# Cross-attention scores as two 64-row matmuls per pair, running maxima as 128-row matmuls, two query projections moved into the first two attention steps

**Profile.** How to read it: one execution, slowest core, us unless ns; L and a number is a source line. 1 busy time by engine, 2 the same in 40 slices (tenths; PEclk the granted TensorE clock), 3 DMA queues, 4 the chain that set the end, 5 groups by cost and what they waited for, 6 DMA issues and landing times.

```text
span 570.4 us, 8806 instructions; the slowest of 8 cores (565.7 to 570.4 us)
## 1 busy us (share of the span) xinstructions
PE 514.2 (90%) x3209; PEld 350.9 (62%) x3209; DVE 336.5 (59%) x605; ACT 290.4 (51%) x470; POOL 147.2 (26%) x176
## 2 busy tenths in 40 slices
PE   4979888798898866999999999999999998999992
PEld 4857666577666645555556555555556443898881
DVE  3743364443476672897777878878787500533346
ACT  4302555435344120458776677767777697422222
POOL 1411958866565427111001001010000000000003
PEclk9989999799998996999999999999999999999997
DMA  8771564574762616946448182662611140222201
GB/s 233 180 222 35 155 181 124 153 144 110 120 205 85 106 56 127 94 116 120 90 85 133 57 128 60 119 116 67 121 57 56 39 123 0 78 72 56 55 2 60
DMA packets 35080, 59.02 MB, mean 103 GB/s; under 512 B 9929, under 2 KB 20874, under 8 KB 35034
## 3 DMA queue, kind: packets, MB, share of 16 engines
q1 hardware_dynamic: 29418, 48.18, 39.2%
q10 hardware_dynamic: 5616, 10.23, 6.6%
HBM read 49.10 MB, written 9.19 MB: 102 GB/s over the span
## 4 chain that ended last, share of the span: by engine, by line
PE 51%; DVE 4%; DMA 3%; issue 1%; ACT 1%; POOL 0%; ACTq 0%; DVEq 0%; POOLq 0%
PE c_ps_st L1731 12%; PE c_ps_pv L1745 11%; PE c_ps_mx L120 10%; DMA low_scratch<-c_size_col 3%; PE f_ps_u L1201 2%; PE f_ps_y L1221 2%; PE f_ps_u L1202 2%; PE f_ps_y L1224 2%; PE f_ps_g L1202 2%; PE f_ps_g L1201 2%; PE c_ps_mx L125 2%; PE c_ps_mx L72 1%; PE c_ps_mx L74 1%; DVE c_pmax L1861 1%; PE c_ps_mx L73 1%
## 5 line engine op out<-in xcount | busy, mean ns | idle before, releaser
L1830 ACT ACTIVATE c_prob<-c_ps_st 120x800 f32<-120x800 f32 (+1 forms) x192 | 156.6, 838 | 80.5 <-PE c_ps_st L1731 77.0
L1861 DVE TENSOR_REDUCE c_pmax<-c_ps_mx 128x1 f32<-128x480 f32 (+1 forms) x252 | 150.7, 651 | 33.2 <-PE c_ps_mx L120 32.7
L1745 PE MATMUL c_ps_pv<-c_prob,vaug 120*17 120x400 f32 (+1 forms) x768 | 83.2, 505 | 2.3 <-issue 2.3
L981 POOL TENSOR_TENSOR e_cx_l<-e_cx_f,e_cx_h 128x480 fp32r<-128x480 f32 (+1 forms) x48 | 61.2, 1284 | 26.8 <-ACT e_cx_h L752 25.8
L1731 PE MATMUL c_ps_st<-c_qst,kst 128*120 128x400 f32 (+1 forms) x144 | 40.8, 374 | 0.2
L1731 PE MATMUL c_ps_st<-qst,kst 128*120 128x400 f32 (+1 forms) x144 | 40.5, 362 | 0.0
L1731 PEld LDWEIGHTS c_ps_st<-c_qst,kst 128*120 128x120 f32 (+1 forms) x144 | 22.4, 182 | 26.5 <-issue 12.6
L1989 POOL CAST gate_h<-c_stage 128x512 fp32r<-128x512 int32 x12 | 7.3, 612 | 117.8 <-DMA c_stage<-gate 117.8
L120 PE MATMUL c_ps_mx<-kst,c_qst 96*128 96x480 f32 (+3 forms) x108 | 37.5, 399 | 0.1
L1731 PEld LDWEIGHTS c_ps_st<-qst,kst 128*120 128x120 f32 (+1 forms) x144 | 24.2, 182 | 18.0 <-issue 15.3
L752 ACT CAST e_cx_h<-e_cx_f 128x480 fp32r<-128x480 f32 (+1 forms) x36 | 21.4, 599 | 26.0 <-PE e_ps_v L634 26.0
(11 more groups left out here) (223 smaller groups left out, 1073.0 us busy)
## 6 DMA issues: line engine op xcount, KB each, us to landing
e_cx_f<-ctxT SPq DMA_DIRECT2D x32, 240.0 KB, 4.2
kst<-kparts_scratch SPq DMA_DIRECT2D x36, 180.5 KB, 6.4
e_cx_f<-ctxT SPq DMA_DIRECT2D x16, 242.0 KB, 3.9
f_stage<-down SPq DMA_DIRECT2D x14, 256.0 KB, 2.9
c_stage<-gate ACTq DMA_DIRECT2D x13, 256.0 KB, 3.2
c_stage<-up ACTq DMA_DIRECT2D x13, 256.0 KB, 2.9
c_stage<-down ACTq DMA_DIRECT2D x13, 256.0 KB, 2.9
e_stage<-wqkv SPq DMA_DIRECT2D x6, 512.0 KB, 5.9
```

The lines of the kernel that those rows point to most:

```text
L981: nc.gpsimd.tensor_tensor(cx_l[:, n % CX, 0:w], cx_f[:, n % CF, 0:w], cx_h[:, n % CX, 0:w].bitcast(F32), ALU.subtract).then_inc(cx_split, 1)
L1745: done = nc.tensor.matmul(ps_pv[32 * c:32 * c + VW, 0:REP * SEQ], vaug[0:KTN[k], b, k, GROUPS * part + c, :], prob[0:KTN[k], s % 2, c, :], ...
L1830: nc.scalar.activation(prob[0:KTN[k], s % 2, 2 * pair:2 * pair + 2, :], ps_st[0:KTN[k], pair, :, 0:REP * SEQ], ACT.Exp).then_inc(exp_done[ ...
L1861: nc.vector.reduce_max(out, scores, AX.X).then_inc(mx_read, 1)
```

**Timings so far.**

| What | Value |
|---|---|
| Profiled execution, its own time | 572.19 us |
| Span of the slowest core | 570.4 us |
| TensorE busy over the span | 514.2 us (90%) |
| VectorE and ScalarE busy over the span | 336.5 us (59%), 290.4 us (51%) |
| 340 to 380 us: TensorE, VectorE, ScalarE busy | 40.00, 31.31, 28.99 us |
| Granted TensorE clock, 340 to 380 us | 1.00 |
| Share of TensorE in the chain that ended last | 51% |
| Exponentials (L1830), each | 838 ns |
| Maxima on VectorE (L1861), each | 651 ns |
| Idle of ScalarE before the first exponential at 231.92 us | 18.87 us |

**Computes.**

```python
x = _rmsnorm(hidden_states, ln_w)                    # (B, 100, 512)
q = einsum('bqd,hd->bqh', x, wq)                     # 32 heads of 16
k = einsum('bkd,hd->bkh', encoder_hidden_states, wk) # 8 kv heads of 16, 1444 tokens
v = einsum('bkd,hd->bkh', encoder_hidden_states, wv)
scores = einsum('bhqd,bhkd->bhqk', q, k) / 4
attn = softmax(scores, axis=-1)
out = einsum('bhqk,bhkd->bhqd', attn, v)             # then wo
```

**Modification.** The stack of the second kv head begins at partition 64 instead of 48, and each head has its own two rows of negated maxima behind its 48 rows. The transposed scores of a head then contract over 50 rows, from 0 to 49 or from 64 to 113, where they contracted over all 128. The maxima's matmuls contract over 128 rows for all batches, where the last two batches had 96. The maxima are tiled per head (3 tiles and 16 columns) instead of over both heads (6 tiles and 32 columns), with the same number of matmuls, 38 a part. The negated maxima are split into high and low ahead of the transpose instead of behind it, and go out in eight DMAs instead of six. The columns of the rest are copied by ScalarE instead of loaded by DMA. ScalarE takes over one high-part copy of each turned output but for the last batch. Two of the four query projections move into steps 0 and 1, four maxima stand behind each one that stays ahead, those two steps take two maxima each, and the lead of the maxima grows from 5 to 6 steps. The order on TensorE in a plain step is the same as before.

```diff
+ROW = 64
-COLS = 2 * REP * SEQ
-FULL, REST = divmod(COLS, P)
-PER_PAIR = FULL * UNITS + 1
+COLS = REP * SEQ
+GROUP_FULL, GROUP_REST = divmod(COLS, P)
+FULL, REST = 2 * GROUP_FULL, 2 * GROUP_REST
+PER_PAIR = FULL * UNITS
...
-            at = STACK * group + HD * r
+            at = ROW * group + HD * r
...
+def copy_rest_queries(nc, queries, rest_queries, copied):
+    for group in range(2):
+        rows = slice(ROW * group, ROW * group + STACK)
+        first = (UNITS - 1) * REST + group * GROUP_REST
+        columns = slice(group * COLS + GROUP_FULL * P, (group + 1) * COLS)
+        nc.scalar.copy(rest_queries[rows, :, first:first + GROUP_REST], queries[rows, :, columns].bitcast(F32)
+                              ).then_inc(copied, 1)
...
-        LEAD = 5
+        LEAD = 6
         AHEAD = 8
+        LATE = 2
...
-            if s < KT - LEAD:
-                return MAXIMA + AHEAD + max(0, -(-(s + 1) * (MAXIMA - AHEAD) // (KT - LEAD)))
+            if s < 0:
+                return MAXIMA + AHEAD
+            if s < KT:
+                slow = MAXIMA + AHEAD + 2 * min(s + 1, LATE)
+                return slow + -(-max(0, s + 1 - LATE) * ((KT + LEAD) * MAXIMA // KT - AHEAD - 2 * LATE) // (KT - LATE))
...
-            parts = [now[0:1], now[1:2], now[2:3], now[3:]]
+            parts = [now[0:2], [], now[2:], []]
...
+            if s < LATE:
+                parts[1] = parts[1] + [("features", CH - LATE + s)]
...
-        for m in range(CH):
-            first += [("features", m)] + [("max", MAXIMA + m * AHEAD // CH + n) for n in range(AHEAD // CH)]
+        for m in range(CH - LATE):
+            first += [("features", m)] + [("max", MAXIMA + m * AHEAD // (CH - LATE) + n) for n in range(AHEAD // (CH - LATE))]
...
-                rows = slice(0, P if b < QB else 2 * STACK)
...
-                scores_to_reduce(nc, ps_mx[:, bank, :], qst[b % QB][rows, at, :], qrest[b % QB][rows, at, :], kst[h % SLOTS][rows, pair, :],
+                scores_to_reduce(nc, ps_mx[:, bank, :], qst[b % QB][:, at, :], qrest[b % QB][:, at, :], kst[h % SLOTS][:, pair, :],
                                  tile, unit).then_inc(mx_full, 1)
...
                 for group in range(2):
-                    done = nc.tensor.matmul(ps_st[0:KTN[k], pair, group, 0:REP * SEQ], kst[h % SLOTS][:, pair, K0[k]:K0[k] + KTN[k]],
-                                            qst[h // HALVES % QB][:, h % HALVES * PAIRS + pair, group * REP * SEQ:(group + 1) * REP * SEQ],
+                    rows = slice(ROW * group, ROW * group + STACK + 2)
+                    done = nc.tensor.matmul(ps_st[0:KTN[k], pair, group, 0:COLS], kst[h % SLOTS][rows, pair, K0[k]:K0[k] + KTN[k]],
+                                            qst[h // HALVES % QB][rows, h % HALVES * PAIRS + pair, group * COLS:(group + 1) * COLS],
                                             start=True, stop=True)
...
+                    nc.vector.tensor_copy(nsplit[:, :, 0, :], nmax[:, :].rearrange("p (g t) -> p g t", t=GROUP_FULL)).then_inc(nhigh_done, 1)
+                    dve.wait_ge(nhigh_done, h)
+                    nc.vector.tensor_tensor(nsplit[:, :, 1, :], nmax[:, :].rearrange("p (g t) -> p g t", t=GROUP_FULL),
+                                            nsplit[:, :, 0, :].bitcast(F32), ALU.subtract).then_inc(nsplit_done, 1)
```

More of the change, by code:

```diff
@@ L62 @@
 REST_COLS = (2 * UNITS - 1) * REST
-MROW_DMAS = 2 * (PAIRS + 1)
+MROW_DMAS = 2 * 2 * 2
 KST_DMAS = 2 * TERMS
-QST_DMAS = 2 * TERMS + TERMS
+QST_DMAS = 2 * TERMS
 def triple(nc, out, lhs, rhs, first=True, end=True):
@@ L81, in load_key_stacks, with load_query_stacks @@
         for r, kind in enumerate((0, 0, 1)):
-            at = STACK * group + HD * r
+            at = ROW * group + HD * r
             src = kparts[kind].rearrange("(h a g d) k -> h g d a k", h=HALVES, a=PAIRS, g=2)
             queue.dma_start(keys[at:at + HD].bitcast(F32), src[part, group]).then_inc(loaded, 16)
-def load_query_stacks(queue, queries, rest_queries, qparts, b, loaded):
+def load_query_stacks(queue, queries, qparts, b, loaded):
     for group in range(2):
         for r, kind in enumerate((0, 1, 0)):
-            at = STACK * group + HD * r
+            at = ROW * group + HD * r
@@ L92, in load_query_stacks @@
             src = qparts[kind, b].rearrange("a (g d i) t -> g d a (i t)", g=2, i=REP)[group]
[L93 to L103, removed]
-        for a in range(PAIRS):
-            queue.dma_start(to[:, a, 0:FULL * P], rows[a * FULL:(a + 1) * FULL, :].bitcast(F32)).then_inc(loaded, 16)
-        queue.dma_start(to[:, :, FULL * P:COLS], rest[:, :].bitcast(F32)).then_inc(loaded, 16)
@@ L109, in maximum @@
-def maximum(n):
-    h, rest = divmod(n, MAXIMA)
-    pair, rest = divmod(rest, PER_PAIR)
-    tile, unit = divmod(rest, UNITS)
+            queue.dma_start(queries[at:at + HD, :, group * COLS:(group + 1) * COLS].bitcast(F32), src).then_inc(loaded, 16)
+def copy_rest_queries(nc, queries, rest_queries, copied):
[5 more added lines that the diff above has]
+                              ).then_inc(copied, 1)
@@ new lines, in load_maxima_rows @@
+def load_maxima_rows(queue, queries, part, rows, rest, loaded):
+    for group in range(2):
+        at = ROW * group + STACK
+        to = queries[at:at + 2, part * PAIRS:(part + 1) * PAIRS, group * COLS:(group + 1) * COLS].bitcast(F32)
+        for a in range(PAIRS):
+            first = (group * PAIRS + a) * 2 * GROUP_FULL
+            queue.dma_start(to[:, a, 0:GROUP_FULL * P], rows[first:first + 2 * GROUP_FULL, :].bitcast(F32)).then_inc(loaded, 16)
+            queue.dma_start(to[:, a, GROUP_FULL * P:COLS], rest[a:a + 1, :, group * GROUP_REST:(group + 1) * GROUP_REST].bitcast(F32)
+                            ).then_inc(loaded, 16)
@@ L114, in maximum, with column @@
+def column(pair, tile):
+    group, tile = divmod(tile, GROUP_FULL)
+    return (group * PAIRS + pair) * GROUP_FULL + tile
+def maximum(n):
+    h, i = divmod(n, MAXIMA)
+    if i >= PAIRS * PER_PAIR:
+        return h, i - PAIRS * PER_PAIR, FULL, 0
+    pair, i = divmod(i, PER_PAIR)
+    tile, unit = divmod(i, UNITS)
     return h, pair, tile, unit
@@ L119, in scores_to_reduce @@
     if tile < FULL:
-        return nc.tensor.matmul(out[:, 0:UN[unit]], queries[:, tile * P:(tile + 1) * P], keys[:, U0[unit]:U0[unit] + UN[unit]],
-                                start=True, stop=True)
+        group, tile = divmod(tile, GROUP_FULL)
+        at = group * COLS + tile * P
+        return nc.tensor.matmul(out[:, 0:UN[unit]], queries[:, at:at + P], keys[:, U0[unit]:U0[unit] + UN[unit]], start=True, stop=True)
     for unit in range(UNITS):
@@ L335, in encode @@
         q0_h, q0_l = oT_h, oT_l
-        pmax = sb("pmax", [P, PAIRS, FULL, UNITS], F32)
+        pmax = sb("pmax", [P, PAIRS * FULL, UNITS], F32)
+        nsplit = sb("nsplit", [P, 2 * PAIRS, 2, GROUP_FULL], F32R)
         prest = sb("prest", [UNITS * REST, PAIRS], F32)
@@ L411, in encode @@
         qst0_in = sem("qst0_in")
+        qrest0_copied = sem("qrest0_copied")
         nmax_done = sem("nmax_done")
-        mhi_done = sem("mhi_done")
+        nhigh_done = sem("nhigh_done")
+        nsplit_done = sem("nsplit_done")
         nrest_done = sem("nrest_done")
@@ L700, in _ @@
                     _, pair, tile, unit = maximum(at[0])
+                    if at[0] == PAIRS * PER_PAIR:
+                        pe.wait_ge(qrest0_copied, 2)
                     out, full = use(s)
@@ L806, in _ @@
                     nc.scalar.mul(q0_h[:, at[0], :], ps_x[:, ring.bank(s), 0:SEQ], SCALE).then_inc(q0_high, 1)
+                elif step == "max" and at[0] == MAXIMA // 2:
+                    act.wait_ge(qst0_ready, 2)
+                    act.wait_ge(qst0_in, 16 * QST_DMAS)
+                    copy_rest_queries(nc, qst0, qrest0, qrest0_copied)
         @block.vector
@@ L935, in _ @@
                     if tile < FULL:
-                        nc.vector.reduce_max(pmax[:, pair, tile, unit:unit + 1], scores[:, 0:UN[unit]], AX.X).then_inc(x_read[ring.bank(s)], 1)
+                        nc.vector.reduce_max(pmax[:, column(pair, tile), unit:unit + 1], scores[:, 0:UN[unit]], AX.X).then_inc(x_read[ring.bank(s)], 1)
                     else:
@@ L1458, in attend @@
         kst = [kst0, kst1] + [sb(f"kst{i}", [P, PAIRS, CTX], F32R) for i in range(2, SLOTS)]
-        qst = [qst0] + [sb(f"qst{b}", [P, KV // 2, COLS], F32R) for b in range(1, QB)]
+        qst = [qst0] + [sb(f"qst{b}", [P, KV // 2, 2 * COLS], F32R) for b in range(1, QB)]
         qrest = [qrest0] + [sb(f"qrest{b}", [P, KV // 2, REST_COLS], F32R) for b in range(1, QB)]
         prob = sb("prob", [KTW, 2, GROUPS, REP * SEQ], F32)
-        pmax = sb("pmax", [P, 2, PAIRS, FULL, UNITS], F32)
+        pmax = sb("pmax", [P, 2, PAIRS * FULL, UNITS], F32)
         prest = sb("prest", [UNITS * REST, 2, PAIRS], F32)
@@ L1465, in attend @@
         nrest = sb("nrest", [PAIRS, REST], F32)
[L1466 to L1469, removed]
```

(70 more changed lines are left out.)

49 lines of the change are left out of this document (24 added, 25 removed).

**Estimate beforehand.** The prediction took TensorE's own sequence to bound the attention's steps. Longer steps, +23 us, and moved projections, -2 us, summed to about +21 us, 596 us, with a range of 562 to 608.

**After the run.** The edit cost 2.6% of the run time.

The changed kernel takes 589.62 us in the median where the kernel before takes 574.61 us on the same chip: a ratio of 1.0259, with a 95% interval of 1.0220 to 1.0297. The kernel is slower by 15 us; 596 us were predicted, with a range of 562 to 608.

What follows compares the result with a forecast made beforehand.

Steps and rivals of the forecast that it cites:

- What bounds the step: In the middle of the attention, TensorE's own sequence sets the step, 2.36 us from one values group to the next.
- The gain: In a plain step, the two score matmuls of each pair overlap, saving 0.17 us a pair, 0.33 us a step.
- The price: In a plain step, five changes of array division instead of two, 0.15 to 0.2 us each: 0.45 to 0.6 us more.
- The sum: Attention steps grow 0.1 to 0.4 us, likeliest 0.3, on some 77 steps: +23 us; about +21 us in all.
- The first steps: The first steps of the attention wait for VectorE and change little; no size was given.
- The moved projections: Two projections moved into the steps fill waits of about 1 us each ahead of them: -2 us.
- The last part: The last part of the attention, without maxima, waits for ScalarE and changes little; no size was given.
- The strongest way to the other side: Attention: half/full-row changes cost almost nothing, whole overlap stays, steps about 2.1 us, 551 us; chance of over 0.5% faster 0.26.

**Why the prediction was right, and where its terms were off.**

The main cause of the slowdown, stated outright: dividing the TensorE array for the transposed scores costs more than the overlap returns. The scores' matmuls now take half of the array's rows, two at a time; the maxima take all of it; the values, of 17 output columns, start four at a time. So a plain step, one with three maxima, goes from one way of dividing to another five times instead of twice. With the two 50-row matmuls of a pair put into the same half, where they cannot overlap, the kernel took 614.1 us, 7.45% over the kernel before; with the scores at full height again and all else of the change kept it took 574.9 us, 0.68% over. The three added changes of division thus cost 6.8%, 39 us, of which the overlap returns 4.9%, 28 us: the changed kernel took 1.0259 times the kernel before (on another chip, each beside its own runs of the kernel before). That leaves 1.9%, 11 us, for the halves. The rest of the change makes up the other 0.7%, 4 us; which part of it does is open.

Point by point:

- *What bounds the step.* The prediction said that TensorE's own sequence sets it, not VectorE or ScalarE. That held: the plain step moved only with what stands on TensorE (2.38 us at full height, 2.59 in halves, 2.94 in one half, 2.21 in halves side by side with the pairs together). But it holds for the plain steps alone, see the sum.
- *The gain.* It expected one stream of 400 columns for each pair, 0.33 us a step, because 32-row matmuls of the self-attention overlap. The runs with the halves side by side and in one half differ by 0.35 us a step. The Trainium skill, "TensorE: Matmul & The Clock Gate", Part 3, says that matmuls in distinct row groups run concurrently; this trace agrees: the two matmuls of each of the 192 pairs start within 0.01 us of each other, where at full height they start 0.18 to 0.29 apart, and a pair's slot is 0.37 us instead of 0.55.
- *The price.* It estimated 0.15 to 0.2 us for each change of division; measured were 0.19 us. In the traces some 0.1 us of it is paid on each side of a change: the next group starts later, and its first weight load begins with its matmul instead of 0.19 us ahead. The gap of 0.1 to 0.2 us, read ahead of the sixteen 32-row matmuls, was one side of a change only, and its row stands where the granted clock rises from 0.50 to 1.00; on core 4, at 1.00, that 512-column matmul starts 0.32 us ahead of the sixteen, 0.11 more than its stream of 0.21. The Trainium skill, "TensorEngine Tiling (Array Packing)", Key Properties, says that changing the mode, and not only the tile, drains the engine. The measured 0.19 us is the whole price; no run here parts a drain from the weight load behind it. Two changes fewer, by putting both pairs' scores together, took 0.38 us off the step, once more 0.19 each.
- *The sum.* A step was to grow by 0.1 to 0.4 us, likeliest 0.3, on 77 steps, +23 us. This term was more than twice too large: on core 0 the halves cost 10.7 us (241.22 us for the 84 steps up to the last part, against 230.53 at full height). The growth was off, 0.21 to 0.22 us in a plain step: its own terms, 0.45 to 0.6 less 0.33, give 0.12 to 0.27, and 0.3 left room for a part of the overlap to fail, but all of it came. The number of steps was off too. Steps with four or five maxima take as long in halves as at full height (2.82 and 2.81 us, 3.38 and 3.37), because their fourth and fifth maxima wait for VectorE to free a PSUM buffer; 56 of the 84 steps grew by over 0.1 us, 0.2 on average. The 596 us came as near as they did because 4.5 us in these steps, put at nothing, and over 1 us of lower clock behind them, put nowhere, made up for part of that. That is luck in the number; the mechanism and the direction are not.
- *The first steps.* They were said to change little, since they wait for VectorE. This step failed: the first of the eight parts grew by 5.4 us on core 0. With the scores at full height it grew by 4.7 us too, and with the old feed of maxima and projections as well by 1.0, so this is the feed, not the halves. The changed kernel takes 49 maxima in steps 2 to 12, counted from 0, where the kernel before takes 40, and VectorE needs 0.65 us for each.
- *The moved projections.* Minus 2 us was said, and the stretch ahead of the first values did shrink by 1.8 us. But it is the same change that sends the nine maxima into the first part, and with both taken back at full height the ratio stayed at 1.0073. The exchange was worth nothing, so minus 2 us as a term of its own was wrong.
- *The last part.* It has no maxima. It was said to change little. Its steps fell from 1.72 and 1.91 us by turns to 1.46 and 1.81, but the end of the part waits for a flag that comes by DMA, and in the mean of the eight cores the part is as long as before, 20.6 us for 20.4. The stage behind it ran 1.6 us longer in that mean, with a lower clock on seven cores (last section).
- *The strongest way to the other side*, changes of division that cost almost nothing and a step of 2.1 us, did not come about; 2.21 us was reached only with two changes fewer.

**What to carry to other kernels.**

Before splitting a matmul into row tiles, count how often the order on TensorE changes between tilings, and price each change at what the trace shows (0.19 us here, more than the 0.17 us of a whole stream of 400 columns at 2.4 GHz); here the split won 1.8% where groups of one tiling stood together, and lost 1.9% where each stood alone, each against full height in the same order. Grouping has a price of its own: at full height, where it saves no change, maxima in one row filled three PSUM buffers, made TensorE wait for VectorE and cost 10 us (584.95 us for 574.93), so the readers' pace has to be looked at in the busiest steps, not in the plain one. The same wait hides the changes of division in those steps, so count the steps that pay before multiplying. Two runs, one without the overlap and one without both the overlap and the dividing, give both prices from the length of one step.

**What the runs showed of the hardware that was not expected.**

The clock fell at the end of the attention, more often after the change. In the profiled execution of the changed kernel seven of eight cores show a granted clock below 1.00 somewhere between 480 and 530 us, where the feed-forward part begins; in that of the kernel before none does. Core 7 of the changed kernel, in windows (length, busy time of TensorE, weight loads, VectorE, ScalarE and GpSimd with their counts, granted clock, DMA share, GB/s):

```profile
488.00:492.00 4.00, 3.81 (x34) 1.11 (x32) 0.00 (x0) 3.77 (x6) 0.00 (x0) 1.00 0.00 0
492.00:496.00 4.00, 0.28 (x4) 0.00 (x0) 0.42 (x2) 0.46 (x1) 0.00 (x0) 0.77 0.00 0
496.00:500.00 4.00, 3.61 (x16) 2.31 (x17) 0.00 (x0) 0.49 (x1) 0.00 (x0) 0.50 0.02 4
500.00:504.00 4.00, 3.70 (x25) 3.41 (x24) 1.97 (x5) 3.08 (x5) 0.00 (x0) 0.87 0.10 12
```

and core 0 of the kernel before, around the same wait:

```profile
482.00:484.00 2.00, 0.03 (x4) 0.00 (x0) 0.42 (x2) 0.26 (x1) 0.00 (x0) 1.00 0.00 0
484.00:488.00 4.00, 3.64 (x29) 2.93 (x30) 0.68 (x2) 1.87 (x3) 0.00 (x0) 1.00 0.03 6
```

TensorE stands still in both until the flag is there. After the change the clock falls to 0.50, the 1.2 GHz level, and the first feed-forward matmuls run at it for over 4 us; before, it stays at 1.00. Behind the last values, the cores with the fall take 87.8 to 88.5 us, and core 5, without it, 86.2.

It is not the halves alone. With full height and the old feed two of eight cores have the same fall, and they are the slowest of that execution (575.5 us, the others 569.5 to 574.0). This is core 4 of that run:

```profile
484.00:488.00 4.00, 1.85 (x19) 0.55 (x18) 0.42 (x2) 1.56 (x2) 0.00 (x0) 1.00 0.00 0
488.00:492.00 4.00, 4.00 (x24) 3.50 (x17) 0.26 (x1) 1.61 (x2) 0.00 (x0) 0.57 0.02 4
```

With both matmuls in one half it is two cores again, with the halves and the pairs together three, and with the two runs at full height that keep the changed feed none. Nor is it the length of the last wait alone: core 0 of the changed kernel fell after an idle time of 1.48 us, this core 4 after 2.15, and core 0 of the kernel before did not after 2.33. The clock fell on core 4 of the changed kernel in the first part too, where it cost 4 us (42.34 us for the part instead of 38.36 on core 0), and that core is the slowest of the profiled run. With the halves and the pairs together, the cores whose clock fell between 480 and 500 us (0.83 on cores 3 and 6, 0.91 on core 4) span 569.2 to 571.0 us, and the five whose clock stayed at 1.00 span 563.8 to 567.3 us. Since the metric is the slowest core, this too kept that kernel from its expected 565 us. Whether the lighter load of TensorE in the last part, the waits or chance makes the clock fall was not tried.
